# Order of the score and maximum matmuls of a head pair in a fused attention and mixture-of-experts block

## The edit

The four matmuls of a step are issued as first head's score, first head's maximum, second head's score, second head's maximum. The maximum's wait for its slot now stands behind the first score. Each matmul, its operands, its PSUM place and the counts of the semaphores stay as they were.

```diff
-            def max_scores(g, c):
-
-                at = place_of_max(g, c)
-                free_slot(at)
-                row_maxima(g, c, at % 3)
-
-            def scores(g, k):
+            def score_head(g, k, half):
 
                 st, pr = divmod(k, HP)
-                at = place_of_scores(g, k)
-                free_slot(at)
-                for half in range(2):
-                    last = pe.matmul(ps[:, 2 * (at % 3) + half, :], head_pair(g, pr, half, True, ROWS)[:, st * P:(st + 1) * P],
-                                     head_pair(g, pr, half, False, ROWS), start=True, stop=True)
-                last.then_inc(s_st, 1)
+                return pe.matmul(ps[:, 2 * (place_of_scores(g, k) % 3) + half, :],
+                                 head_pair(g, pr, half, True, ROWS)[:, st * P:(st + 1) * P],
+                                 head_pair(g, pr, half, False, ROWS), start=True, stop=True)
+
+            def max_head(g, c, half):
+
+                pr, t = divmod(c, TB)
+                return pe.matmul(ps[:, 2 * (place_of_max(g, c) % 3) + half, :],
+                                 head_pair(g, pr, half, False, MAX_ROW)[:, t * P:(t + 1) * P],
+                                 head_pair(g, pr, half, True, MAX_ROW), start=True, stop=True)
+
+            def scores_and_maxima(g, k):
+
+                free_slot(place_of_scores(g, k))
+                if g + 2 < GROUPS:
+                    score_head(g, k, 0)
+                    free_slot(place_of_max(g + 2, k))
+                    max_head(g + 2, k, 0)
+                    score_head(g, k, 1).then_inc(s_st, 1)
+                    max_head(g + 2, k, 1).then_inc(s_smax, 1)
+                else:
+                    score_head(g, k, 0)
+                    score_head(g, k, 1).then_inc(s_st, 1)
...
-                        scores(g, HP * st + pr)
-                        if g + 2 < GROUPS:
-                            max_scores(g + 2, HP * st + pr)
+                        scores_and_maxima(g, HP * st + pr)
```

## What the kernel has to compute

```python
xn = _layernorm(x, axis=-1)
qkv = (xn @ Wqkv_w.T + Wqkv_b).reshape(b, s, 3, H, HD)
q, k, v = (qkv[:, :, 0], qkv[:, :, 1], qkv[:, :, 2])
scores = jnp.einsum('bthd,bshd->bhts', q, k) * softmax_scale
attn = jax.nn.softmax(scores, axis=-1)
ctx = jnp.einsum('bhts,bshd->bthd', attn, v)
x = x + ctx.reshape(b, s, d) @ out_w.T + out_b + expert_mixture(xn)
```

## Baseline

| What | us |
|---|---|
| median of 3 runs | 440.74 |
| the profiled execution's time | 440.07 |
| its span | 438.3 |
| TensorE matmul busy | 393.7 (90%) |
| TensorE weight load busy | 257.7 (59%) |
| VectorE busy | 280.4 (64%) |
| ScalarE busy | 264.2 (60%) |
| GpSimd busy | 193.4 (44%) |

### One profiled run, no edit

How to read it: one execution, slowest core, us unless ns; L and a number is a source line. 1 busy time by engine, 2 the same in 40 slices (tenths; PEclk the granted TensorE clock), 3 DMA queues, 4 the chain that set the end, 5 groups by cost and what they waited for, 6 DMA issues and landing times.

```text
span 438.3 us, 7140 instructions
## 1 busy us (share of the span) xinstructions
PE 393.7 (90%) x2773; PEld 257.7 (59%) x2773; DVE 280.4 (64%) x353; ACT 264.2 (60%) x348; POOL 193.4 (44%) x264
## 2 busy tenths in 40 slices
PE   6868971995999999999698999999999999999993
PEld 5866851994989898898583334343444434343332
DVE  4986541249375665755538888878788887887002
ACT  2555440553475573654527787777777787777871
POOL 2254733065533334234607984558687411111110
PEclk9989995897999999999879999999999999999998
DMA  6792999061873666522007663251816001000101
GB/s 207 239 382 96 340 362 333 17 190 47 267 192 117 233 186 199 177 79 94 31 3 191 161 140 73 72 97 37 194 51 135 13 3 49 3 3 3 44 7 48
DMA packets 35948, 56.05 MB, mean 128 GB/s; under 512 B 4350, under 2 KB 22796, under 8 KB 35916
## 3 DMA queue, kind: packets, MB, share of 16 engines
q1 hardware_dynamic: 27344, 34.22, 23.8%
q0 software_dynamic: 7344, 20.20, 17.8%
q10 hardware_dynamic: 1228, 1.19, 0.8%
HBM read 37.37 MB, written 17.83 MB: 126 GB/s over the span
## 4 chain that ended last, share of the span: by engine, by line
PE 62%; DVE 15%; issue 7%; POOL 6%; DMA 5%; ACT 3%; SPq 0%; DVEq 0%; ACTq 0%; POOLq 0%
PE ps L1263 12%; PE ps L1244 10%; PE ps L1141 8%; PE ps L1011 8%; PE ps L1012 7%; PE ps L1013 7%; PE ps L1006 6%; PE ps L1283 4%; POOL slots_scratch L451 3%; DVE negm L915 2%; DVE wi_l L889 2%; DMA xd_even<-slots_scratch 2%; DVE xn L787 2%; DMA slots_scratch<-xn,to_slot 2%; DMA acc<-in_L_attn_hidden_states 1%
## 5 line engine op out<-in xcount | busy, mean ns | idle before, releaser
L915 DVE TENSOR_REDUCE negm<-ps 128x2 f32<-128x1024 f32 x128 | 156.3, 1224 | 51.9 <-PE ps L1141 49.7
L733 ACT ACTIVATE probs<-ps 128x1024 f32<-128x1024 f32 x128 | 130.6, 1024 | 28.3 <-PE ps L1244 26.4
L438 POOL TENSOR_TENSOR wo_l<-raw_wo,wo_h 128x1024 fp32r<-128x1024 f32 x16 | 38.4, 2398 | 93.4 <-ACT wo_h L633 93.4
L1263 PE MATMUL ps<-probs,vslot 128*32 128x256 f32 (+1 forms) x896 | 78.2, 421 | 1.4 <-ACT poT L714 1.2
L941 DVE TENSOR_TENSOR hidden<-g,hidden 128x640 fp32r<-128x640 f32 x32 | 40.3, 1261 | 43.3 <-ACT hidden L684 43.3
L1244 PE MATMUL ps<-stack 50*128 50x512 f32 x256 | 63.9, 496 | 0.0
L1141 PE MATMUL ps<-stack 48*128 48x512 f32 x256 | 58.5, 453 | 2.0 <-DVE negm L915 1.0
L1244 PEld LDWEIGHTS ps<-stack 50*128 50x128 f32 x256 | 23.8, 183 | 48.1 <-issue 39.5
L470 POOL DMA_DIRECT2D stack<-parts_scratch x96 | 49.0, 522 | 2.7 <-issue 1.4
L1011 PE MATMUL ps<-xdT_h,wi_h 128*128 128x320 f32 x128 | 41.6, 325 | 1.7 <-DVE xdT_l L894 1.7
L1011 PE MATMUL ps<-hidden,wo_h 128*128 128x320 f32 x128 | 43.0, 336 | 0.0
(11 more groups left out here) (150 smaller groups left out, 605.3 us busy)
## 6 DMA issues: line engine op xcount, KB each, us to landing
stack<-parts_scratch POOLq DMA_DIRECT2D x96, 128.0 KB, 3.5
raw_wi<-in_L_ffn_wi SPq DMA_DIRECT2D x16, 512.0 KB, 4.7
raw_wo<-in_L_ffn_wo SPq DMA_DIRECT2D x16, 512.0 KB, 5.0
parts_scratch<-parts SPq DMA_DIRECT2D x16, 512.0 KB, 7.7
slots_scratch<-zeros POOLq DMA_DIRECT2D x1, 2560.0 KB, 16.0
acc<-in_L_attn_hidden_states SPq DMA_DIRECT2D x4, 512.0 KB, 5.1
expert_rows_scratch<-y_rows SPq DMA_DIRECT2D x8, 256.0 KB, 2.1
out<-acc SPq DMA_DIRECT2D x3, 512.0 KB, 2.9
```

The costliest lines, as they stand in the source:

```text
L438: pool.tensor_tensor(piece(k, wi_l, wo_l), piece(k, raw_wi, raw_wo), piece(k, wi_h, wo_h).bitcast(F32), ALU.subtract).then_inc(w_lo[k], 1)
L733: act.activation(probs[:, st, HP * pr:HP * pr + HP, :], ps[:, 2 * slot:2 * slot + 2, :], ACT.Exp, scale=SCALE).then_inc(s_exp, 1)
L915: dve.tensor_reduce(negm[:, g % 2, c:HG * TB:8], ps[:, slot:slot + 2, :], AX_X, ALU.max, negate=True).then_inc(s_red, 1)
L1263: last = pe.matmul(ps[32 * j:32 * j + 32, 6, col], vslot[:, u, st, j, :], probs[:, st, j, col], start=(st == 0), stop=(st == TB - 1 and ha ...
```

## A guess before measuring

It took TensorE with its handshake to ScalarE to set the pace in attention. The loop's 0.18 us over an ordinary step, times 112 steps, gave 20 us more and a forecast of 460 us, 8 times in 10 within 448 to 472.

## Timing with the edit

Change in run time: +6.1%.

The changed kernel takes 467.86 us (median of 4 runs, 466.4 to 468.37), the kernel before 440.64 us (median of 4, 439.49 to 442.01). The ratio is 1.0611, with a 95% interval of 1.0572 to 1.065. It is slower by 27.2 us.

What follows compares the result with a forecast made beforehand.

Steps and rivals of the forecast that it cites:

- A loop of 1.62 us: Attention steps of the first 14 groups: exponential 1.02 us, release 0.06, maximum and second score together 0.54, closing in turn.
- 0.18 us lost in each of 112 steps, 20 us: Attention, first 14 groups: the 1.62 us loop against an ordinary step of 1.44 us, 0.18 us times 112 steps, 20 us.
- Long steps only hide part of the loop: Attention steps lengthened by turns and projections can hide part of the loop, but no longer average out with short ones; unsized.
- The row halves overlap less: TensorE's attention matmuls: two on one row half follow one another, where a pair takes 0.44 us start to start; no total.
- The way to the other side: Attention: loop hides under 1.54 us mean step, second score returns before 0.54, some 4 us of load waits go; 437 us; faster 0.07.

## Looking back

### Why the prediction was right on the direction and the loop, and short on the size

Measured were 27.2 us more (440.64 to 467.86 us), within the range of 448 to 472 us; forecast were 19.3 us (440.74 to 460). The main cause is that the second head's score, on which the next exponential depends, was put behind the first maximum's wait for the exponential of the step before. ScalarE and TensorE then take turns: exponential 1.02 us, release 0.05 us, second score back at ScalarE after 0.54 us. With the wait moved ahead of the second score alone, and the matmuls in their old order, the kernel took 460.34 us against 441.81 us, 18.5 us more. With the changed order but an exponential cut to a quarter, so that the loop is shorter than a step, the kernel took 436.54 us against 434.0 us for the old order with the same cut. The other 7.5 us came when the first maximum, too, was put ahead of the second score.

- **A loop of 1.62 us, from exponential 1.02, release 0.06 and the score's way to its reader 0.54 us: right.** In the changed kernel's trace the steps that wait last 1.62 us, or 1.68 us where the score comes back after 0.60 us; from the second score's start to the exponential the median is 0.542 us over the 67 steps in which the score goes with the maximum. Taking the old kernel's 0.54 us for a pair was sound.
- **0.18 us lost in each of 112 steps, 20 us: near for the wait, by luck.** It set the loop against one step of 1.44 us, called ordinary, and took the same difference everywhere. But a floor is paid step by step. With the wait alone moved, the half of the steps with medians of 1.17 to 1.31 us lost 0.31 to 0.44 us each, and the other half, of 1.60 to 2.57 us, lost nothing, the longest even gaining 0.22 us. The mean came to 0.16 us per step, so this kernel's 460.34 us met the forecast of 460 us, though no kind of step lost 0.18 us.
- **Long steps only hide part of the loop: this is the step that failed.** They do hide the wait. But the prediction had no term for steps in which nothing waits, and the change costs time there too. In 45 of the 112 steps, as the traces show, ScalarE learns of the pair of scores 0.75 us after the first score's start in place of 0.52 us, since the first maximum is issued ahead of the second score. With that place in the order added to the wait, 460.34 us became 467.86 us, 7.5 us more, and the mean loss of a step 0.23 us in place of 0.18 us, about 26 us in 112 steps.
- **The row halves overlap less: not so.** The 0.44 us that it read from one start to the next held a wait for the exponential; where nothing waits, the next pair follows after 0.34 us, and the four matmuls of a step take 0.67 us in either order. With the exponential cut to a quarter the changed order cost 2.5 us, by the traces 1.4 us of it in the one group whose exponential was left whole.
- **The way to the other side, a second score sooner than 0.54 us and fewer waits of the loads: neither came.** The shortest returns were 0.53 us, and the waits of the maximum's loads for the exponential rose from 8.6 to 17.0 us.

### What to carry to other kernels

A wait in TensorE's stream held the matmul issued behind it here, though that one needed nothing of what was awaited. Whatever feeds another engine should stand ahead of a wait for that same engine, or the two engines work in turns and not side by side. To price such a loop, compare its length with each kind of step it will bound, not with the mean: the short steps pay in full, and the long ones gave back little or nothing here. And look at the steps that don't wait as well: work issued ahead of what another engine reads delayed the report of it by 0.23 us.

### What the runs showed of the hardware that was not expected

By the profile's records TensorE didn't always start the four matmuls in the order of issue. In 45 of the 112 steps of the changed kernel the second score, on the other row half, started 0.10 to 0.33 us ahead of the first maximum that is issued before it; with the exponential cut to a quarter it did so in 105 steps. Where the maximum had to wait for its slot, 67 steps in the changed kernel, the second score stayed behind it and started 0.003 us after it.

The ends were reported in order all the same: the count for the scores came 0.022 us after the end of the first maximum's record, 0.75 us after the first score's start, against 0.52 us where both scores were issued first. So an order that looks alike in the start times, with 0.67 us for the four matmuls either way, made the reader's start differ by 0.23 us.
